# Four of the eight row-bias tiles made inside the first batch's clip loop, with separate waits

**Profile.** How to read it: one execution, slowest core, us unless ns; L and a number is a source line. 1 busy time by engine, 2 the same in 40 slices (tenths; PEclk the granted TensorE clock), 3 DMA queues, 4 the chain that set the end, 5 groups by cost and what they waited for, 6 DMA issues and landing times.

```text
span 807.7 us, 13840 instructions
## 1 busy us (share of the span) xinstructions
PE 726.1 (90%) x5077; PEld 421.3 (52%) x5085; DVE 722.5 (89%) x1499; ACT 648.9 (80%) x892; POOL 64.1 (8%) x84
## 2 busy tenths in 40 slices
PE   6599989998989999899989998999998998989795
PEld 4222675336843378335863368533783347733485
DVE  2788898999899988998989989999889999899786
ACT  5588697986988788897888969888688978889474
POOL 0101000010101001010010100001010100101000
PEclk9699999999999999999999999999999999999788
DMA  7514375244644286152851537434572428515100
GB/s 258 133 27 88 70 180 122 59 85 103 163 89 88 56 176 139 53 99 59 183 144 40 101 82 177 98 65 80 131 164 60 92 54 186 131 30 99 27 1 26
DMA packets 40978, 81.11 MB, mean 100 GB/s; under 512 B 6096, under 2 KB 23504, under 8 KB 40912
## 3 DMA queue, kind: packets, MB, share of 16 engines
q0 software_dynamic: 10368, 37.75, 22.8%
q1 hardware_dynamic: 29680, 42.29, 21.9%
q10 hardware_dynamic: 864, 0.20, 0.1%
HBM read 8.92 MB, written 4.19 MB: 16 GB/s over the span
## 4 chain that ended last, share of the span: by engine, by line
PE 39%; DVE 29%; ACT 18%; issue 9%; DMA 4%; SPq 0%; DVEq 0%; ACTq 0%; POOLq 0%
DVE p_sb L830 7%; DVE e_sb L830 6%; PE ps_rest L642 6%; PE ps_u L733 5%; PE ps_u L627 5%; ACT p_sb L472 5%; PE ps L721 4%; PE ps L587 4%; ACT p_sb L466 4%; DMA acc<-u_sb 3%; DVE u_sb L815 3%; PE ps L600 2%; ACT p_sb L405 2%; DVE p_sb L946 2%; DVE u_sb L892 2%
## 5 line engine op out<-in xcount | busy, mean ns | idle before, releaser
L405 ACT ACTIVATE p_sb<-ps 128x1024 f32<-128x1024 f32 x184 | 178.8, 1027 | 15.8 <-PE ps L587 8.2
L830 DVE SCALAR_TENSOR_TENSOR p_sb<-p_sb,clip_t 128x1024 f32<-128x1024 f32 x161 | 188.3, 1215 | 0.0
L587 PE MATMUL ps<-q_st,k_st 128*128 128x512 f32 x448 | 141.5, 427 | 12.3 <-ACT p_sb L405 7.7
L627 PE MATMUL ps_u<-p_sb,v_sb 128*32 128x512 f32 x736 | 119.8, 597 | 11.6 <-DVE acc L815 7.0
L587 PEld LDWEIGHTS ps<-q_st,k_st 128*128 128x128 f32 x448 | 73.5, 189 | 105.3 <-ACT p_sb L405 66.8
L733 PE MATMUL ps_u<-u_sb,p_sb 128*128 128x128 f32 x1024 | 124.9, 275 | 0.0
L642 PE MATMUL ps_rest<-p_sb,ones 128*32 128x512 f32 x736 | 121.8, 602 | 0.0
L733 PEld LDWEIGHTS ps_u<-u_sb,p_sb 128*128 128x128 f32 x1024 | 120.3, 192 | 1.3
L466 ACT ACTIVATE p_sb<-p_sb,sd_col 128x1024 f32<-128x1024 f32 x64 | 73.2, 1144 | 23.8 <-DVE row_max L946 23.8
L721 PE MATMUL ps<-ident,p_sb 128*128 128x128 f32 x512 | 69.9, 279 | 21.0 <-ACT p_sb L472 20.5
L414 ACT ACTIVATE u_sb<-ps_rest 128x1024 f32<-128x1024 f32 (+1 forms) x72 | 66.6, 925 | 25.0 <-PE ps_rest L642 25.0
(11 more groups left out here) (119 smaller groups left out, 912.1 us busy)
## 6 DMA issues: line engine op xcount, KB each, us to landing
acc<-u_sb POOLq DMA_DIRECT2D x40, 512.0 KB, 4.5
q_st<-u_sb SPq DMA_DIRECT2D x112, 128.0 KB, 2.4
k_st<-u_sb SPq DMA_DIRECT2D x112, 128.0 KB, 2.4
xb_sb<-rows POOLq DMA_DIRECT2D x16, 512.0 KB, 4.5
xb_sb<-x_sb POOLq DMA_DIRECT2D x16, 512.0 KB, 6.3
x_sb<-in_x SPq DMA_DIRECT2D x8, 512.0 KB, 4.2
out_dram<-u_sb SPq DMA_DIRECT2D x16, 256.0 KB, 2.3
u_sb<-in_adj SPq DMA_DIRECT2D x4, 512.0 KB, 8.3
```

What stands on the lines that cost most here:

```text
L405: act.activation(slot(g), ps[g % 2][:], ACT.Exp, scale=SCALE).then_inc(exp_ready, 1)
L587: mm = pe.matmul(ps[g % 2][:, s], k_st[:, h, j * P:(j + 1) * P], q_st[:, h, s], start=True, stop=True)
L627: mm = pe.matmul(ps_u[d, s], v_sb[:, j, d], probs(j, h, half), start=True, stop=True)
L830: dve.scalar_tensor_tensor(out=slot(g), in0=slot(g), scalar=LO, in1=clip_t[:, j, :], op0=ALU.max, op1=ALU.min).then_inc(probs_ready, 1)
```

**Old kernel.**

- Median of 3 runs: 808.55 us (807.97 to 808.84)
- Profiled execution, own time: 809.66 us
- Profiled execution, span: 807.7 us
- PE busy: 726.1 us (90%)
- DVE busy: 722.5 us (89%)
- ACT busy: 648.9 us (80%)
- Granted TensorE clock, mean over the span: 0.968 of full speed

**Computes.**

```python
scores = clip(q @ k.T / sqrt(Dh), -10, 10)          # 4 heads
scores = where(adj == 0, -10, scores)
attn = softmax(scores)
x = _layernorm(x + _layernorm(attn @ v @ Wo.T + bo + x) * gamma + beta)

Wh = x @ W
e = Wh @ a[:D] + (Wh @ a[D:]).T
e = where(e > 0, e, 0.2 * e)
e = where(adj > 0, e, -inf)                          # the row bias: 0 or -1e30
x = _layernorm(x + elu(softmax(e) @ Wh))
```

**Patch.** The four bias tiles whose integers lie in slots that will be overwritten (4 to 7) are made first, in the prologue. The other four are made by VectorE inside the first batch's loop, one each behind the clips of steps 8, 12, 16 and 20. ScalarE waits before its loop for 12 counts in place of 16. TensorE has no such wait before the first batch's scores; it waits for 16 at the start of the rest of that batch's work (`layers(0)`), whose clock-keeping matmuls read `bias_n`. VectorE's own wait for 16 stands after its first loop.

```diff
+        BIAS_DVE = {8: 0, 12: 1, 16: 2, 20: 3}
...
         @block.scalar
...
-            act.wait_ge(adj_cmp, 2 * NT)
+            act.wait_ge(adj_cmp, NT + NT // 2)
             first_layer(0, False)
...
         @block.tensor
...
             def layers(i, last):
+
+                if i == 0:
+                    pe.wait_ge(adj_cmp, 2 * NT)
...
             pe.wait_ge(consts, 4)
-            pe.wait_ge(adj_cmp, 2 * NT)
             first_layer(0, False)
...
         @block.vector
...
+            def row_bias(t):
+                dve.tensor_scalar(bias_n[:, t, :], adj_i[t], 0.0, NEG_BIG, ALU.is_le, ALU.mult
+                                  ).then_inc(adj_cmp, 1)
...
                     if g in SCALE_AT:
                         scale(i, SCALE_AT[g])
+                    if i == 0 and g in BIAS_DVE:
+                        row_bias(BIAS_DVE[g])
...
-            for t in range(NT):
-                dve.tensor_scalar(bias_n[:, t, :], adj_i[t], 0.0, NEG_BIG, ALU.is_le, ALU.mult
-                                  ).then_inc(adj_cmp, 1)
-            dve.wait_ge(adj_cmp, 2 * NT)
+            for t in range(NT // 2, NT):
+                row_bias(t)
             dve.wait_ge(wa_ps, 2)
             dve.tensor_copy(wac[:], ps_u[:, HALF:HALF + 2]).then_inc(wa_ready, 1)
             first_layer(0, None)
+            dve.wait_ge(adj_cmp, 2 * NT)
```

**After the run.** The kernel needs nearly the same time, 0.44% less.

The changed kernel takes 805.98 us (803.88 to 807.31, 8 runs) beside 808.75 us of the kernel before on the same chips (807.76 to 811.82, 8 runs): a ratio of 0.9956 with a 95% interval of 0.9942 to 0.9969, so about 3.6 us faster (2.5 to 4.7); the two medians alone lie 2.8 us apart. The profiled execution took 804.69 us, its span is 802.8 us.

A forecast was written before the change was run, and what follows sets the result against it. VectorE was taken to set the pace at the prologue's end, with TensorE waiting on its eighth bias tile. 808.55 - 3.14 (earlier start) - 0.1 (clock's earlier rise) = 805.3 us, range 803.6 to 806.4.

The forecast's parts named there:

- The start of TensorE: End of prologue: TensorE no longer idles from 24.97 to 28.11 us, so the first batch's chain starts 3.14 us earlier.
- The price: First batch's loop: four tiles of 0.62 to 0.81 us return, 2.5 to 3.25 in all; nearly nothing reaches TensorE.
- ScalarE's count: End of prologue: reached when four tiles are made, about 24.8 us, while ScalarE has clip tiles to make until 26.
- VectorE sets the pace at the end of the prologue: End of prologue: TensorE stands still for 3.14 us until VectorE writes the eighth bias tile; the score buffers are free by 23.04.
- The clock: Prologue's end: falls to 1.2 GHz at about 25.2 us all the same; first scores about 2.09 again; earlier rise gives 0.1.
- The thin 5 us: Before about 25.2 us: the thin stretch after which the clock was expected to fall even without TensorE's idle stretch.
- The 0.1: Term of the sum: 0.1 us gained because the clock rises a little earlier.
- The way to a slower kernel: First batch: four tiles push the chain at 0.81 each (+3.25), two more score pairs at 2.09 (+1.9): 810.6 us; slower 0.03.

**Why the prediction was right, and where a term of it was too small.**

The main cause of the gain: TensorE no longer waits, before the first batch's scores, for bias tiles that it reads only much later. That wait was worth 3.0 us. Two kernels show it that differed in the change alone, while idle matmuls, whose results nobody reads, held the clock at its upper level in both (eleven more of them fill the idle stretch of the one that waits): from the prologue's last matmul to the first product with `v` they took 13.89 and 10.89 us, and their times were 2.94 us apart. The clock adds to it: without idle matmuls the changed kernel was also 0.6 to 1.9 us quicker from its first scores to that product. The whole gain is 3.6 us by the ratio of 0.9956 (0.9942 to 0.9969).

- **The start of TensorE: it stands still for 3.14 us, and the whole first batch hangs on the scores behind.** Right. With the start alone held until 28.87 us, and the four tiles still in the loop, the time was 808.92 us, a ratio of 0.9990 (0.9976 to 1.0004) to the kernel before: no gain clear of the noise was left.

- **The price: four tiles inside the loop give back nearly nothing, since VectorE's scaling of the product has about 1.7 us before TensorE needs it.** Right, and nearer the cheap end of the 0.62 to 0.81 us reckoned for a tile. A tile took 0.69 us in the loop. With four of them, the 39.98 us from the first product until VectorE scales the batch's last tile stayed 39.98.

- **ScalarE's count, reckoned to be reached at about 24.8 us.** Late by 0.8 us, and harmless. The four tiles that are made first in the prologue took 3.25 us whichever they were: before the change tiles 0 to 3 came first and took 3.25, and tiles 4 to 7 took the 2.48 that the prediction used; with tiles 4 to 7 first it was these that took 3.25. So the count came at 25.62, but ScalarE made clip tiles until 25.78 anyway.

- **VectorE sets the pace at the end of the prologue.** Right only by way of a wait. VectorE's work did not have to move at all: with all eight tiles left in the prologue and only the waits changed, the kernel took 806.18 us, a ratio of 0.9947 (0.9925 to 0.9968), and the stretch up to the first product took 13.41 us beside 13.42 with four tiles moved. VectorE then starts its clips 2.9 us after TensorE's scores, but TensorE still goes into the first sums, which read the clips, without a pause. The prediction did not separate the waits from the move of the tiles; the waits are the cause, and the move adds nothing that these runs can measure. ScalarE's lower count was part of the waits in every run that kept the gain and was not tried by itself.

- **The clock: it falls all the same at about 25.2 us, the first scores take about 2.09 us again, and 0.1 us stands in the sum for it.** This is the term that was mis-sized. In both profiles of the changed kernel, and in that of the waits alone, the clock stayed at its upper level through the second pair of scores (1.14 us) and fell ahead of the third, 1.0 to 1.1 us into the gap behind the second pair. In the two profiles of the kernel before and in that of the held start it had fallen 0.2, 0.9 and 1.2 us after the prologue's last matmul had ended, with no matmul to follow. The thin 5 us ahead of that point, on which the prediction counted, are the same in all six; the scores that now follow at once are what differs. How much the thin stretch contributed to the earlier fall was not tried, since the idle matmuls that held the clock up filled part of it too. Two pairs at 1.14 in place of 2.09 us save 1.9 us. Some of it is lost again, because the kernel before did not always pay in full: in its second profile the clock rose earlier, within the first sums. From the prologue's last matmul to the first product its two profiles took 18.50 and 17.14 us and those of the changed kernel 13.42 and 13.44, so the gain there was 5.1 and 3.7 us, of which 3.2 and 3.1 is the earlier start and 1.9 and 0.6 the clock. The 0.1 should have been 0.6 to 1.9.

- **The way to a slower kernel** asked that each tile in the loop push the chain and that two more pairs of scores run at 2.09 us. Neither came: the chain did not move, and two pairs fewer ran at 2.09.

So the forecast of 805.3 us is near the measured 805.98 for a sum that had the wait right (3.14 forecast, 3.0 to 3.2 measured), the tiles right (0), and the clock too small. The forecast's base was 808.55, and the kernel before took 808.75 beside the changed one and 809.76 later on; the ratio is the better judge, and by it the gain is 3.6 us where 3.25 was forecast. The 5.1 us of the first pair of profiles is more than the mean gain, the 3.7 of the second is near it. Single executions differ elsewhere as well. From the first batch's residual copy by ScalarE to the end, the first two profiles took 724.8 and 725.2 us, and the six later ones (these two kernels again and four variants) 723.6 to 725.7. The prologue's last matmul began anywhere between 24.36 and 27.63 us in the eight, at 24.64 and 25.19 in the kernel before and at 24.36 and 26.72 in the changed kernel, so this spread is not the change either.

A part of the clock's cost is still there: with idle matmuls added to the changed kernel the stretch up to the first product took 10.89 us. The time was 804.09 us, a ratio of 0.9926 (0.9903 to 0.9950) to the kernel before; that interval overlaps the changed kernel's own, so the further gain is shown in the stretch and not yet in the time.

**What to carry to other kernels.**

A wait on one count for "everything is made" can charge an engine for things that it does not read yet (here 3.0 us of TensorE's time); ask at each engine which of the counted things it reads next, and put the wait there, before moving any work. When an idle stretch of TensorE is closed, look at what the granted clock did in it and behind it: here the clock gave 0.6 to 1.9 us beside the 3.0 of the wait. And when a change bundles a wait with a move of work, time each alone: here the changed waits kept the gain without the move.

**What the runs showed of the hardware.**

The clock changed its level at different points of the same program. In two executions of the kernel before it fell at about 25.2 and 26.4 us, 0.5 and 1.2 us behind the start of the prologue's last matmul, and rose at about 42.2 and 40.1 us, 17.6 and 14.9 us behind that start, once behind and once within the same sums. From the first scores to the first product with `v` the two took 15.03 and 13.82 us. "TensorE: Matmul & The Clock Gate" of the Trainium skill, in the section "What's actually happening", says that the window of the clock gate's monitor is free-running and does not start anew with the kernel, so that the point of the change depends on where in it the first matmul lands. These profiles agree with that, since the same program met the change at different places; no run here shows the monitor itself.

A bias tile of 128 x 1024 from int32 to bf16 took VectorE 0.69 us in the loop, but two of the eight in the prologue took 1.05 and 1.07 us. In the kernel before these two ran from 23.56 to 25.60 us, while ScalarE made clip tiles (22.87 to 26.06) and GpSimd issued the residual's DMAs (23.07 to 25.11). The tile behind them took 0.67 us although ScalarE was still at its clip tiles, so these alone do not slow a tile; whether GpSimd's issuing does was not tried.
